# Keys and values of the second context attention made once, beside other work; feed-forward normalizations of the second layer without their turned copy

## The edit

- The context's mean square, its scaled and turned copy, the gain into the weights, mask and fill move into the block of the self-attention before, mostly to GpSimd. The eight loads move to that stage's layernorm.
- The keys of all four batches are made in the layernorm of the context attention: the mask is multiplied into the rope table of the keys; the values come from one product of 308 columns.
- The mean square of the normalized x is not computed from it. A layer-normalized row has the mean square var/(var+1e-5), so the second normalization is a factor and a summand on the variance (`times`, `eps`), which also hold the scale of the scores.
- In the loop the four heads' exponentials are four instructions with a bias (the negated maximum) that also sum; the subtraction and the sum on VectorE are gone. The scores need one addition (fill) in place of two operations.
- In the feed forward, gain and shift of the first normalization are applied while copying the turned tiles out of PSUM; the residual gets gain, shift and b2 on GpSimd during the products. The second normalization turns nothing; its shift is added to X ahead.

The diff, cut to its core, `layernorm` first:

```diff
...
-            nc.vector.tensor_scalar(T.ln_var_eps[:, :], T.ln_mv[:, :, 1], eps, None, ALU.add).then_inc(T.ln_var, 1)
+            if times is None:
+                nc.vector.tensor_scalar(T.ln_var_eps[:, :], T.ln_mv[:, :, 1], eps, None, ALU.add).then_inc(T.ln_var, 1)
+            else:
+                nc.vector.tensor_scalar(T.ln_var_eps[:, :], T.ln_mv[:, :, 1], times, eps, ALU.mult, ALU.add).then_inc(T.ln_var, 1)
...
-            if gain is not None:
-                for c in range(B):
-                    ts = slice(c * TPB, (c + 1) * TPB)
-                    dve.wait_ge(T.ln_even, NT // 2 * n + TPB // 2 * (c + 1))
-                    dve.wait_ge(T.ln_odd, NT // 2 * n + TPB // 2 * (c + 1))
-                    link(nc.vector.tensor_tensor(dst[:, ts, :], dst[:, ts, :], tiled(gain, TPB), ALU.mult))
-                    nc.vector.tensor_tensor(dst[:, ts, :], dst[:, ts, :], tiled(shift, TPB), ALU.add).then_inc(T.ln_affine, 1)
+            if aside is not None:
+                aside[1](dve)
             for c in range(1, B, 2):
                 dve.wait_ge(T.ln_turned, B * n + c + 1)
-                nc.vector.tensor_copy(dstT[:, c * S:(c + 1) * S], T.bank[c][:, :])
+                if columns is None:
+                    nc.vector.tensor_copy(dstT[:, c * S:(c + 1) * S], T.bank[c][:, :])
+                else:
+                    nc.vector.tensor_scalar(dstT[:, c * S:(c + 1) * S], T.bank[c][:, :], columns[:, 0:1], columns[:, 1:2],
+                                            ALU.mult, ALU.add)
 
         @block.tensor
         def _(pe):
+            if aside is not None:
+                aside[0](pe)
```

The second layer's two attentions:

```diff
...
-        layernorm(nc, T, T.X[:, :, :], T.LNX[:, :, :], T.LNT[:, :], loads, loaded)
+        layernorm(nc, T, T.X[:, :, :], T.LNX[:, :, :], T.LNT[:, :], loads, loaded, more=F.loads, more_sem=F.loaded,
+                  zeros=[F.k[:, :, :, :]])
...
+                    if b == 0:
+                        pe.wait_ge(F.normed, 1)
+                        for c in range(B):
+                            last = nc.tensor.transpose(T.bank[7][:, c * L:(c + 1) * L], F.cn[:, c, :], T.ident[0:L, 0:L])
+                        last.then_inc(F.turned, 1)
...
+                    else:
+                        pe.wait_ge(F.context_ready, 1)
...
+                act.wait_ge(F.eps_added, 1)
+                nc.scalar.activation(F.rms[:, :], F.rms[:, :], ACT.Sqrt).then_inc(F.rooted, 1)
...
+                    if b == 0:
+                        act.wait_ge(F.turned, 1)
+                        nc.scalar.activation(F.ctxT[:, :], T.bank[7][:, 0:B * L], ACT.Copy).then_inc(F.context_ready, 1)
...
+                dve.wait_ge(F.squared, 1)
+                link(nc.vector.tensor_reduce(F.rms[:, :], F.cn[:, :, :], axis=AX, op=ALU.add))
+                nc.vector.tensor_scalar(F.rms[:, :], F.rms[:, :], 1.0 / D, 1e-6, ALU.mult, ALU.add).then_inc(F.eps_added, 1)
+                dve.wait_ge(F.rooted, 1)
+                nc.vector.reciprocal(F.rms[:, :], F.rms[:, :]).then_inc(F.inverted, 1)
...
+            @block.gpsimd
+            def _(pool):
+                nc.gpsimd.tensor_tensor(F.cn[:, :, :], T.CTX[:, :, :], T.CTX[:, :, :], ALU.mult).then_inc(F.squared, 1)
+                pool.wait_ge(F.loaded, 16 * len(F.loads))
+                nc.gpsimd.tensor_scalar(F.gain[:, :], F.gain[:, :], 1.0, None, ALU.add).then_inc(F.scaled, 1)
+                nc.gpsimd.tensor_copy(F.keep[:, :, :], F.keep_bits[:, :, :]).then_inc(F.scaled, 1)
+                pool.wait_ge(F.inverted, 1)
+                nc.gpsimd.tensor_tensor(F.cn[:, :, :], T.CTX[:, :, :], spread(F.rms[:, :], D), ALU.mult).then_inc(F.normed, 1)
+                pool.wait_ge(F.scaled, 2)
+                for weights in (F.wk[:, :, :], F.wq[:, :, :], F.wv[:, :]):
+                    nc.gpsimd.tensor_scalar(weights, weights, F.gain[:, 0:1], None, ALU.mult)
+                nc.gpsimd.tensor_scalar(F.fill[:, :, :], F.keep[:, :, :], -1.0, 2.3819763e38, ALU.add, ALU.mult)
+                for i in range(2):
+                    nc.gpsimd.tensor_tensor(F.ktrig_kept[:, i, :, :], F.keep[:, :, :], tiled(F.ktrig[:, i, :], B), ALU.mult)
...
+        def keys_on_tensor(pe):
+
+            for i in range(2):
+                nc.tensor.matmul(kbank[i][:, 0:W], F.wk[:, i, :], F.ctxT[:, :], start=True, stop=True).then_inc(F.made, 1)
+            nc.tensor.matmul(vbank[:, 0:W], F.wv[:, :], F.ctxT[:, :], start=True, stop=True).then_inc(F.made, 1)
+
+        def keys_on_vector(dve):
+
+            for i in range(2):
+                dve.wait_ge(F.made, i + 1)
+                nc.vector.tensor_tensor(F.krot[:, i, :], kbank[i][:, 0:W], F.ktrig_kept[:, i, :, :].rearrange("p b l -> p (b l)"), ALU.mult)\
+                    .then_inc(F.rotated, 1)
+            dve.wait_ge(F.rotated, 2)
+            for h in range(H):
+                rows = slice(h * HD, (h + 1) * HD)
+                nc.vector.tensor_tensor(F.k[rows, :, h, :], F.krot[rows, 0, :].rearrange("p (b l) -> p b l", b=B),
+                                        F.krot[rows, 1, :].rearrange("p (b l) -> p b l", b=B), ALU.add)
+
+        def values_on_scalar(act):
+
+            act.wait_ge(F.made, 3)
+            nc.scalar.activation(F.vT[:, :], vbank[:, 0:W], ACT.Copy)
+        both = 1.0 + 1e-6
+        layernorm(nc, T, T.X[:, :, :], T.LNX[:, :, :], T.LNT[:, :], eps=HD * 1e-6 * 1e-5, times=HD * both,
+                  aside=(keys_on_tensor, keys_on_vector, values_on_scalar))
...
+                def project(b):
+
+                    for i in range(2):
+                        if b:
+                            pe.wait_ge(read, 2 * (b - 1) + i + 1)
+                        nc.tensor.matmul(pj[i][:, :], F.wq[:, i, :], T.LNT[:, b * S:(b + 1) * S], start=True, stop=True)\
+                            .then_inc(projected, 1)
+                project(0)
+                for h in range(H):
+                    rows = slice(h * HD, (h + 1) * HD)
+                    for b in range(B):
+                        last = nc.tensor.matmul(T.bank[2 + h][0:L, b * D:(b + 1) * D], F.vT[rows, b * L:(b + 1) * L], F.wo[rows, :],
+                                                start=True, stop=True)
+                    last.then_inc(vo_made, 1)
+                project(1)
+                for i in range(NT + VLAG):
+                    if i < NT:
+                        b = i // TPB
+                        if i % TPB == 0:
+                            pe.wait_ge(q_ready, b + 1)
+                        if i >= 2:
+                            pe.wait_ge(filled, i - 1)
+                        nc.tensor.matmul(sbank[i % 2][:, 0:W], q[:, b % 2, i % TPB * P:(i % TPB + 1) * P],
+                                         F.k[:, b, :, :].rearrange("p h l -> p (h l)"), start=True, stop=True).then_inc(scored, 1)
+                    if i % TPB == 0 and TPB <= i < NT - TPB:
+                        project(i // TPB + 1)
+                    j = i - TLAG
+                    if 0 <= j < NT:
+                        pe.wait_ge(normal, j + 1)
+                        if j >= 2:
+                            pe.wait_ge(copied, j - 1)
+                        else:
+                            pe.wait_ge(vo_taken, j + 1)
+                        for h in range(H):
+                            last = nc.tensor.transpose(tbank[j % 2][0:L, h * P:(h + 1) * P], pr[:, j % RING, h * L:(h + 1) * L],
+                                                       T.ident[:, :])
+                        last.then_inc(turned, 1)
+                    j = i - VLAG
+                    if j >= 0:
+                        pe.wait_ge(copied, j + 1)
+                        if j >= 2:
+                            pe.wait_ge(added, j - 1)
+                        else:
+                            pe.wait_ge(vo_taken, H)
+                        for h in range(H):
+                            last = nc.tensor.matmul(obank[j % 2][:, 0:D], prT[:, j % 2, h * P:(h + 1) * P], F.vo[:, j // TPB, h, :],
+                                                    start=(h == 0), stop=(h == H - 1))
+                        last.then_inc(pv_done, 1)
...
+            @block.scalar
+            def _(act):
+                for h in range(H):
+                    act.wait_ge(vo_made, h + 1)
+                    nc.scalar.activation(F.vo[:, :, h, :], T.bank[2 + h][0:L, :].rearrange("p (b d) -> p b d", b=B), ACT.Copy)\
+                        .then_inc(vo_taken, 1)
+                for i in range(NT + TLAG):
+                    if i < NT:
+                        act.wait_ge(maxed, i + 1)
+                        if i >= RING:
+                            act.wait_ge(turned, i - RING + 1)
+                        for h in range(H):
+                            cols = slice(h * L, (h + 1) * L)
+                            out = nc.scalar.activation(pr[:, i % RING, cols], z[:, i % 2, cols], ACT.Exp, bias=nmx[:, i % RING, h:h + 1],
+                                                       accum_out=rs[:, i % RING, h:h + 1])
```

(178 more changed lines are left out.)

52 lines of the change are left out of this document (38 added, 14 removed).

## The program it belongs to

```python
# L2 context attention: x is the layer-normalized x, mem_seq the context
xn = _rmsnorm(x, rms_scale)          # x * rsqrt(mean(x^2) + 1e-6) * (1 + scale)
mn = _rmsnorm(mem_seq, rms_scale)
q = _apply_rope(einsum('BTD,NDH->BTNH', xn, q_w), q_pos) * HEAD_DIM ** (-0.5)
k = _apply_rope(k, k_pos)            # k, v = mn @ kv_w, one head shared by 4
logits = einsum('BTKGH,BSKH->BKGTS', q, k)
masked = where(mem_mask, logits, MASK_FILL)
enc = einsum('BKGTS,BSKH->BTKGH', softmax(masked), v)
out = einsum('BTNH,NHD->BTD', enc, out_w)
# L2 feed forward, after its own attention with experts
src = _ln(src + src2, ln1_g, ln1_b)
src2 = relu(src @ W1 + b1) @ W2 + b2
return _ln(src + src2, ln2_g, ln2_b)  # and this is added to x
```

## Baseline

| what | before |
|---|---|
| time, median of 3 runs (lowest to highest) | 2432.96 us (2431.89 to 2436.9) |
| the profiled execution: its own time, its span | 2428.8 us, 2427.0 us |
| mean granted TensorE clock | 0.925 |
| busy over the span: TensorE, VectorE, ScalarE, GpSimd | 88%, 71%, 50%, 46% |
| second layer's self-attention, with its layernorm | 891.3 to 947.4 us |
| second context attention: its layernorm begins | 947.7 us |
| its preparing block | 954.4 to 965.9 us |
| its main block, first product to last statistics | 966.2 to 1054.1 us |
| feed forward: first layernorm, first product | 1994.6 us, 2005.3 us |
| feed forward: last sum of the products, second layernorm | 2035.4 us, 2037.7 us |
| next layer's layernorm begins | 2054.9 us |

### Its profile

The page is one execution under the profiler, slowest core; times in us unless marked ns, Lnnn a source line. Parts: engine busy times, 40 slices in busy tenths (PEclk is TensorE's granted clock), DMA queues, the critical chain, the costliest instruction groups (busy, mean ns, idle before and its releaser), DMA issues. The chain is left out here.

```text
span 2427.0 us, 37747 instructions
## 1 busy us (share of the span) xinstructions
PE 2139.5 (88%) x12822; PEld 1485.8 (61%) x12822; DVE 1719.1 (71%) x3653; ACT 1202.4 (50%) x2492; POOL 1126.3 (46%) x1322
## 2 busy tenths in 40 slices
PE   6999779677999986758999999999999986979889
PEld 3666557455688864445666666666666644647656
DVE  5778678655788875776776777777766665369578
ACT  6888645323566653234444444544444443444445
POOL 5332028001699950118675776667666610004245
PEclk8999889867999998678999999999999997989899
DMA  1000015000767610022443434343443431000085
GB/s 49 2 2 3 7 38 133 7 6 21 164 152 156 151 37 20 1 69 39 97 95 80 103 72 106 75 103 80 93 93 72 86 80 40 2 1 1 14 189 128
DMA packets 64904, 161.91 MB, mean 67 GB/s; under 512 B 7995, under 2 KB 19004, under 8 KB 57417
## 3 DMA queue, kind: packets, MB, share of 16 engines
q1 hardware_dynamic: 64712, 159.50, 28.7%
HBM read 156.46 MB, written 3.01 MB: 66 GB/s over the span
## 5 line engine op out<-in xcount | busy, mean ns | idle before, releaser
L2395 PE MATMUL bank<-l2h_og,l2h_wo 128*128 128x512 f32 x512 | 260.4, 593 | 1.7 <-DVE LNT L2656 1.6
L2505 ACT ACTIVATE l2h_pr<-twin,l2h_nmx 128x512 f32<-128x512 f32 x256 | 176.0, 688 | 152.1 <-PE bank L2384 105.3
L2497 ACT ACTIVATE l2h_prT<-bank 128x512 f32<-128x512 f32 x256 | 151.6, 592 | 195.6 <-PE bank L2384 195.6
L1209 POOL TENSOR_TENSOR l1m_hid_lo<-l1m_hid,l1m_hid_hi 128x512 fp32r<-128x512 f32 x128 | 210.2, 1661 | 45.8 <-ACT l1m_hid_hi L1136 45.4
L2659 DVE TENSOR_REDUCE l2h_nmx<-twin 128x2 f32<-128x1024 f32 x128 | 156.2, 1220 | 91.1 <-PE twin L2373 91.0
L2734 POOL TENSOR_TENSOR l2h_vs<-l2h_vg 128x256 f32<-128x256 f32 x256 | 192.9, 754 | 20.3 <-DVE l2h_vg L2632 20.3
L2632 DVE TENSOR_TENSOR l2h_vg<-bank,l2h_gv 128x512 f32<-128x512 f32 x256 | 175.1, 684 | 34.3 <-POOL l2h_vs L2734 20.8
L2644 DVE TENSOR_TENSOR l2h_og<-bank,l2h_gt 128x512 f32<-128x512 f32 x256 | 173.3, 680 | 4.6 <-PE bank L2395 2.7
L2729 POOL TENSOR_TENSOR l2h_plain<-l2h_plain,l2h_rotated 128x512 f32<-128x512 f32 x64 | 82.5, 1289 | 171.0 <-DVE l2h_rotated L2625 171.0
L2384 PE MATMUL bank<-ident,l2h_pr 128*128 128x128 f32 x1024 | 160.8, 279 | 0.0
L2384 PEld LDWEIGHTS bank<-ident,l2h_pr 128*128 128x128 f32 x1024 | 116.7, 140 | 66.9 <-issue 43.1
(11 more groups left out here) (613 smaller groups left out, 5876.6 us busy)
## 6 DMA issues: line engine op xcount, KB each, us to landing
l2h_gt<-l2m_gate_rows SPq DMA_DIRECT2D x128, 512.0 KB, 7.1
l1m_c<-l1m_weights SPq DMA_DIRECT2D x62, 512.0 KB, 6.5
l3m_c<-l3m_weights SPq DMA_DIRECT2D x30, 512.0 KB, 6.5
l0m_c<-l0m_weights SPq DMA_DIRECT2D x14, 512.0 KB, 7.1
l1m_w<-in_l1m_pairs SPq DMA_DIRECT2D x32, 192.0 KB, 6.5
l2h_fresh<-in_l2m_wqkv SPq DMA_DIRECT2D x8, 768.0 KB, 4.3
l2h_wo<-in_l2m_wo SPq DMA_DIRECT2D x8, 512.0 KB, 3.6
l0m_w<-in_l0m_pairs SPq DMA_DIRECT2D x8, 192.0 KB, 5.5
```

What stands on the lines that cost most here:

```text
L1209: nc.gpsimd.tensor_tensor(hid_lo[:, h % RING, :], hid[:, h % HELD, :], hid_hi[:, h % RING, :], ALU.subtract)\
L2395: nc.tensor.matmul(ybank[:, :], wo[s][:, e, :], og[:, e % 4, :], start=(e == 0), stop=(e == E - 1))\
L2497: nc.scalar.activation(prT[:, j // 2 % 2, h, :, j % 2 * P:(j % 2 + 1) * P], tbank[:, :].rearrange("p (c q) -> p c q", c=TPB), ACT.Copy).th ...
L2505: nc.scalar.activation(pr[:, h, :], sbank[:, h, :], ACT.Exp, bias=nmx[:, k % 2, h:h + 1], accum_out=rs[:, g % 2, t, h:h + 1]).then_inc(exp ...
```

## Expected

The prediction took VectorE to bound the loop at the higher clock and TensorE at 0.50. Its terms, -11.8 + 2 + 1.5 + 1 - 24 - 4.2 - 5.1 = -40.6 us, gave 2392 us, between 2379 and 2411.

## On the chip

Run time went down by 2.3%.

The kernel after takes 2373.36 us (median of 4 runs, 2371.28 to 2376.91), beside 2432.43 us for the kernel before on the same chip. The ratio is 0.9769, 95% interval 0.9752 to 0.9787: 59.1 us less. The profiled execution has a span of 2369.5 us (2427.0 before), the mean granted clock is 0.940 (0.925). The stages that the change touches took 223.5 us of the profile before, and not some 190: 56.4 of self-attention, 106.8 of context attention and 60.3 of feed forward.

The account below looks back on a forecast made before the run.

Parts of the forecast that it names:

- The preparing block: Second context attention, ahead of its products: nothing overlaps this block, so all its 11.8 us go.
- The second layernorm: Layernorm of the second context attention: gets the keys ahead of its turns and copies, about 2 us more.
- the lead: Second context attention, first product to first tile: small value products and a second query product add about 1 us.
- The loop: Second context attention, 16 tiles and tail: 3.0 us a tile plus a tail of 6, about 54 us, 24 less.
- The self-attention before it: Stage ahead of the second context attention: waits once for the turned context, about 1.5 us more.
- The feed forward: Its first layernorm ends some 4.2 us earlier; its second normalization takes about 12 us, 5.1 less.
- Unchanged code: Stages whose code stays the same: the forecast's sum has no term for them.
- The rival: TensorE at 0.50 through the whole loop, later attention with experts 15 us or more slower: about 2440 us; slower had 0.01.

## Looking back

### Why the prediction came out too slow

Forecast were 2392 us, 2379 to 2411, and a gain of 40.6 us; measured were 2373.4 us and 59.1.

**The main cause of the measured outcome** is the loop of the second context attention with its tail, 31.6 of the 57.5 us between the two profiles. Its 16 tiles took 68.4 us from first to last and now take 37.5. The largest share of these 30.9 us belongs to the value pieces of the next batch, for which TensorE waited between two tiles: with them left out of the kernel before, the tiles took 54.3 us. Much of the rest is work of VectorE, which was busy over 9 us in 10 once those waits were gone. With the keys left out of that kernel too the tiles took 49.7; the kernel after with its softmax put back on VectorE took 43.4, and the kernel after 37.5. So the values account for 14.1, the keys, whose rotation is VectorE's, for 4.6, what else was folded for 6.3 (in it the product with mask and root, 0.54 us a tile; the 6.3 were not taken apart) and the moved softmax for 5.9, each by the difference of two kernels in this order. Another order would share it out otherwise: in the kernel before, the moved softmax alone was worth 3.5. Beside the loop, the preparing block of 11.8 us is gone. A part of the outcome, up to 12.2 us, stands in stages whose code did not change.

**The preparing block, 11.8 us.** Right: nothing overlapped it, and all of it went. The second layernorm grew by 0.8 us and not by 2, and the lead, from the first product to the first tile, shrank by 1.1 us where 1 us more was forecast. That is the granted clock, which was 0.50 there before and 0.80 after: the same new lead took 7.0 us at 1.00 in one profile and 11.9 us at 0.57 in another, the old one 9.9 at 0.50.

**The loop: the step that failed.** The forecast took 3.0 us a tile and a tail of 6, 54 us in all and 24 less; measured were 2.5 us a tile and a tail of 9.3, 46.8 us and 31.6 less. So the pace was the mis-sized term, and the longer tail took some of its error back. The pace rested on loads of 2.6 us a tile for TensorE and 2.3 for VectorE and ScalarE, with something added for fear of the clock. The windows from first to last tile, 15 steps each, first before, then after:

```profile
976.03:1044.38 68.35, 49.62 (x217) 35.81 (x216) 50.72 (x140) 15.99 (x43) 9.36 (x14) 0.71 0.00 1
```
```profile
968.98:1006.50 37.52, 30.05 (x176) 22.49 (x175) 25.17 (x80) 26.22 (x128) 9.79 (x14) 0.95 0.00 1
```

In the kernel after TensorE is busy 2.0 us a step, VectorE and ScalarE 1.7, at a clock of 0.95. In the kernel before VectorE is busy 3.4 us of a step of 4.6, and not 4.1: the forecast took a window of 9.08 us VectorE in 10 for the rule, and that window lay at the end, where no batch was left to prepare and the tiles came after 3.0 us. That VectorE bound the loop was right for the steps with key pieces and the last ones. It was wrong for those with value pieces: in each of three batches TensorE waited up to 4.3 us for a small copy that stood behind the exponential in ScalarE's order, and the scores of the next tile stood behind that wait. With the softmax alone moved in the kernel before, VectorE lost two operations of about 0.48 us a tile and the tiles went only from 68.4 to 64.9 us. Nor was half clock the bound there: at a clock of 0.50 the step to the fifth tile took 5.39 us in the kernel before and 2.73 with the value pieces left out of it.

**The self-attention before it, 1.5 us more.** The forecast had it nearly right, though the two profiles differ by 5.3. Most of that is the granted clock, 0.95 before and 0.88 after: the stage took 56.4 us at 0.95 without the moved preparation and 57.5 at 0.96 with it; at 0.88 it took 60.4 to 60.7 without and 61.7 with it. So the preparation costs about 1 us.

**The feed forward, 4.2 and 5.1 us.** The first came as forecast, 3.9 us. The second gave 3.0, the other term that was mis-sized: VectorE's scaling now runs beside GpSimd's sums, and is held up by them. Timeline of the kernel after:

```profile
1993.71 1.11 DVE L3086 TENSOR_SCALAR l2f_scaled<-LNX,ln_rstd,ln_shift 128x128 f32<-128x128 f32 x4
...
1995.35 1.55 DVE L3086 TENSOR_SCALAR l2f_scaled<-LNX,ln_rstd,ln_shift 128x128 f32<-128x128 f32 x2
1995.51 1.30 POOL L3129 TENSOR_TENSOR X<-X,l2f_scaled 128x512 f32<-128x512 f32 x1 [19.75 <-DVE l2f_scaled L3093]
...
1999.63 1.64 POOL L3129 TENSOR_TENSOR X<-X,l2f_scaled 128x512 f32<-128x512 f32 x1 [0.76 <-DVE l2f_scaled L3093]
2000.26 1.56 DVE L3109 TENSOR_TENSOR X<-X,l2f_scaled 128x512 f32<-128x512 f32 x1
```

Four scalings alone take 1.11 us, two beside a GpSimd sum 1.55; the sum on VectorE takes 1.56, where an operation of its size and kind takes 0.69 us ahead of GpSimd's first sum. The two slowed pairs and the sum cost about 2.9 us. The Trainium skill, SBUF — State Buffer, section "SBUF: two separate sides", says that GpSimd and a VectorE operation in a two-port mode or with two inputs in SBUF hold a shared port pair for a whole instruction, and that the other blocks. These rows agree: the slowed pair ends 0.09 us after GpSimd's sum, and the slowed sum, which has two inputs in SBUF, 0.55 us after it, a little less than the 0.69 us that it takes alone.

**Unchanged code: the second step that failed.** The forecast put it at nothing, without a reason; the two profiles differ there by 12.2 us (third layer 9.6, attention with experts 2.4, the start 0.2). Added to the steps: loop 7.6, lead 2.1, layernorm 1.2, feed forward -2.4 and self-attention -3.8, these 12.2 make the 16.9 us by which the profiles beat the sum. The third layer goes with its granted clock: in eight profiles of the same code it took from 372.1 us at 0.91, in the kernel before, to 362.5 at 0.94, in the kernel after and in the kernel before with the softmax alone moved. The same four products took 1.96 us in one profile and 3.75 in the next. The Trainium skill, TensorE: Matmul & The Clock Gate, section "What's actually happening", calls the number of a kernel's first products that run at half clock variable from run to run; these four agree, in the middle of a kernel. Whether the change itself shifts the clock of later stages was not shown: it would take many profiles of both kernels. Scatter between runs alone does not account for it all: the medians differ by 59.1 us, and even the slowest run of the kernel after is 52.4 us faster than the fastest of the kernel before, while the stages that the change touches give 45.3 us between the profiles, or 50.6 without the self-attention.

**The rival**, half clock through the whole loop, did not come: the granted clock from first to last tile was 0.95.

### What to carry to other kernels

Before pricing a software pipeline by the load of its fullest engine, take the steps between its tiles one by one: where some are long and the last ones short, look in the longest wait of each in-order engine for a small copy that stands behind another tile's work. Leaving such pieces out of the loop was worth 14.1 of 68.4 us here, while relieving the engine that looked full was worth 3.5 alone; with the pieces gone the same relief was worth 5.9. And where work moves to GpSimd, look for VectorE operations beside it: here two of 0.28 us each took 1.55 us together beside a sum on GpSimd.

### What the runs showed of the hardware

Stages with the same code differ between profiles by more than small changes are worth, and their length goes with the granted clock: the third layer by 9.6 us between 0.91 and 0.94, the self-attention by 4.3 us between 0.95 and 0.88. Nineteen runs of the kernel before lay between 2422.44 and 2437.25 us. A low clock costs by what it meets: at 0.50 a tile without value pieces still took 2.7 us, with VectorE busy for 2.6 of them, and at a mean of 0.60 the tail of the loop took 15.0 us where it took 10.1 at 1.00.
